# Expert tile assignment laid between attention batches, router weights written right after slots, and the last batch summed and stored in halves

**Profile.** The page is one execution under the profiler, slowest core; times in us unless marked ns, Lnnn a source line. Parts: engine busy times, 40 slices in busy tenths (PEclk is TensorE's granted clock), DMA queues, the critical chain, the costliest instruction groups (busy, mean ns, idle before and its releaser), DMA issues.

```text
span 296.8 us, 7007 instructions
## 1 busy us (share of the span) xinstructions
PE 284.9 (96%) x2215; PEld 266.0 (90%) x2215; DVE 236.9 (80%) x702; ACT 203.1 (68%) x447; POOL 167.1 (56%) x170
## 2 busy tenths in 40 slices
PE   8899799994999999999999999999999999999995
PEld 8677578674999999999999999999999999998993
DVE  4999974877366759898989898989898989865973
ACT  3697578650123447899999999999999988865230
POOL 3357747777777604587555555555555555566800
PEclk9999999999899999999999999999999999999999
DMA  6924734111558821587777887888777777739642
GB/s 201 304 85 141 208 147 128 54 50 56 164 145 256 322 73 40 193 264 251 263 249 244 238 260 246 268 244 263 242 247 258 258 252 256 248 104 390 241 141 71
DMA packets 40532, 59.85 MB, mean 202 GB/s; under 512 B 5360, under 2 KB 24432, under 8 KB 40272
## 3 DMA queue, kind: packets, MB, share of 16 engines
q1 hardware_dynamic: 35696, 49.44, 53.8%
q0 software_dynamic: 4800, 9.97, 9.4%
HBM read 45.24 MB, written 15.17 MB: 203 GB/s over the span
## 4 chain that ended last, share of the span: by engine, by line
PE 82%; DVE 13%; issue 1%; DMA 1%; ACT 1%; POOL 0%; DVEq 0%; POOLq 0%
PE bank L1333 20%; PE bank L1105 12%; PE bank L1106 12%; PE bank L1107 12%; PE bank L1254 4%; PE bank L1308 3%; PE bank L1263 3%; PE bank L1286 3%; PE bank L1177 2%; DVE stats L645 2%; PE bank L1288 2%; PE bank L1277 2%; PE bank L1180 2%; DVE xT_lo L705 1%; DVE wide L662 1%
## 5 line engine op out<-in xcount | busy, mean ns | idle before, releaser
L404 POOL DMA_INDIRECT result<-h_sb,wide x86 | 85.8, 997 | 66.6 <-ACT h_sb L566 52.3
L1105 PE MATMUL bank<-parts_hi,xT_hi 128*128 128x256 f32 x258 | 83.0, 322 | 0.2 <-DVE parts_lo L1021 0.2
L1333 PE MATMUL bank<-down,wide 128*128 128x128 f32 x516 | 78.4, 275 | 0.0
L398 POOL DMA_INDIRECT slot_x<-wide,slot x64 | 62.9, 984 | 25.2 <-issue 17.7
L560 ACT ACTIVATE gate_sb<-bank,down 128x256 f32<-128x256 f32 x129 | 61.1, 474 | 19.2 <-PE bank L1107 18.5
L1107 PE MATMUL bank<-parts_hi,xT_lo 128*128 128x256 f32 x258 | 72.8, 282 | 0.0
L1106 PE MATMUL bank<-parts_lo,xT_hi 128*128 128x256 f32 x258 | 72.6, 281 | 0.0
L1333 PEld LDWEIGHTS bank<-down,wide 128*128 128x128 f32 x516 | 68.2, 191 | 0.3 <-DVE wide L1027 0.2
L1027 DVE SCALAR_TENSOR_TENSOR wide<-bank,down,gate_sb 128x256 f32<-128x256 f32 x129 | 61.7, 478 | 3.5 <-ACT gate_sb L560 1.8
L1105 PEld LDWEIGHTS bank<-parts_hi,xT_hi 128*128 128x128 f32 x258 | 49.2, 191 | 0.6 <-DVE parts_lo L1021 0.6
L1106 PEld LDWEIGHTS bank<-parts_lo,xT_hi 128*128 128x128 f32 x258 | 49.1, 190 | 0.0
(11 more groups left out here) (133 smaller groups left out, 501.6 us busy)
## 6 DMA issues: line engine op xcount, KB each, us to landing
up<-in_expert SPq DMA_DIRECT2D x43, 384.0 KB, 3.3
down<-in_expert SPq DMA_DIRECT2D x43, 259.0 KB, 4.0
wide<-slot_x SPq DMA_DIRECT2D x43, 132.0 KB, 3.1
kT_all<-result SPq DMA_DIRECT2D x4, 512.0 KB, 5.6
v_all<-result SPq DMA_DIRECT2D x4, 512.0 KB, 10.0
out<-x_all SPq DMA_DIRECT2D x8, 256.0 KB, 2.4
slot_x<-in_pads SPq DMA_DIRECT2D x12, 132.0 KB
x_all<-in_x SPq DMA_DIRECT2D x3, 512.0 KB, 6.4
```

What stands on the lines that cost most here:

```text
L398: nc.gpsimd.indirect_dma_start(slot_x, bass.IndirectOffsetOnAxis(ap=slot[:, k, t:t + 1], axis=0), wide[k][:, t, :], None).then_inc(pushed[ ...
L404: nc.gpsimd.indirect_dma_start(result, bass.IndirectOffsetOnAxis(ap=xs_sb[j % ROW_RING][:, s, D:D + 1].bitcast(u32), axis=0), ys_sb[:, j % ...
L1105: mm(dst, w_high, x_high, start=True, stop=False)
L1333: last = mm(bank[u][:, s * D:(s + 1) * D], eact[:, u, c, s * P:(s + 1) * P], e2_sb[j % WEIGHT_RING][:, W_DOWN + c * D:W_DOWN + (c + 1) * D ...
```

**Starting point.**

| what | before |
|---|---|
| measured time, median of 3 | 300.42 us |
| the profiled execution's own time | 298.63 us |
| its span in the profile | 296.8 us |
| PE (TensorE matmul) busy | 284.9 us, 96% |
| DVE (VectorE) busy | 236.9 us, 80% |
| POOL (GpSimd) busy | 167.1 us, 56% |
| low part of batch 4 (DVE xT_lo L705) in the chain of waits | starts at 35.02, 0.61 long |
| first push of group 2 (POOL L398) | starts at 42.09, after 2.96 idle, released by DVE wide L713 |
| last push (POOL L398) | starts at 101.95, 0.96 long |
| last add (DVE x_all L882) | starts at 293.35, 0.69 long |

**Task.**

```
def attn(x):                      # x: layernormed tokens, (8, 512, 128)
    q, k, v = (gelu(x @ W1 + b1) @ W2 + b2 for each of q, k, v)
    scores = tril(q @ k.T) / sqrt(128 * 256)          # no softmax
    return layernorm(scores @ v) * ln_w + ln_b

def ffn(x):                       # geglu(a, g) = a * gelu(g)
    ys = geglu(x @ Ws1 + bs1) @ Ws2 + bs2             # shared expert
    top_val, top_idx = top_k((x @ Wr + br) / 1.5, 2)
    top_w = softmax(top_val)
    yE = geglu(x @ We1[e] + be1[e]) @ We2[e] + be2[e]  # e = 0..11
    return ys + sum over the two chosen e of top_w * yE

xn = layernorm(x)
out = x + attn(xn) + ffn(xn)
```

**Modification.** The assignment is cut up. `count_tiles` and `ended_regions` stay where `assign` was, and the counters of its first two operations now release TensorE into attention. `owners` follows the first `scores_diag`, `ended_tiles` and `begins` lie around batch 0 of attention, and `starts`, whose last operation releases SyncE, behind `states_out` of batch 1. SyncE loads the weights of tiles 0 and 1 ahead of the zero rows, and of tiles 2 to 4 behind them. In routing, `weights(0)`, `weights(1)` and `weights(2)` follow `place` of their group at once, the gap's tanh of group 2 comes one item earlier on ScalarE, and `a_low(4)` moves into `choose_and_root(2, 4)`. At the end, TensorE no longer sums the routed results of batch 7; VectorE adds them between the shared products, the adds of batch 6 move ahead, and batch 7's shared result is made in two banks, added in halves and stored in halves.

```
@@ -57,7 +57,7 @@
 EG = E * GT
 ITEMS = 3 * BATCH
 WARM = 80
-LEAN_AT = {5: 1, 11: 2, 16: 3, 22: 4}
+LEAN_AT = {5: 1, 16: 3, 22: 4}
 
 WEIGHT_RING = 5
 ROW_RING = 8
@@ -79,15 +79,14 @@
 BIAS_AT = {j + 2: b for j, b in SCALE_AT.items()}
 
 EARLIER = AHEAD + 2 * BATCH
-SUMMED = {2: EARLIER + 2, 3: EARLIER + 5, 4: EARLIER + 8, 5: EARLIER + 11, 6: EARLIER + 14, 7: EARLIER + 15}
-
-DOWN_FREE = {5: EARLIER + 5, 6: EARLIER + 8, 7: EARLIER + 11}
-
+SUMMED = {2: EARLIER + 2, 3: EARLIER + 5, 4: EARLIER + 8, 5: EARLIER + 12, 6: EARLIER + 16}
+HALF_SUMMED = (EARLIER + 17, EARLIER + 18)
+
+DOWN_FREE = {5: EARLIER + 5, 6: EARLIER + 8, 7: EARLIER + 12}
 
 POOL_SUMS = (0, 1)
-PE_SUM = 7
-LOADS = (2, 3, 0, 4, 1, 5, 7, 6)
-STORES = (2, 3, 4, 0, 5, 1, 6, 7)
+LOADS = (2, 3, 0, 4, 1, 5, 6, 7)
+STORES = (2, 3, 4, 0, 5, 1, 6)
 
 
 C_ID = 0
@@ -246,6 +245,9 @@
         def batch(ap, b):
             return ap[:, b * TPB:(b + 1) * TPB, :]
 
+        def half(ap, n):
+            return ap[:, n * TPB // 2:(n + 1) * TPB // 2, :]
+
         def tiles_of(g):
             b, n = GROUPS[g]
             return slice(b * TPB, (b + n) * TPB)
@@ -268,6 +270,10 @@
             if b < AHEAD - 1:
                 return bank[2 + b % 2]
             return bank[3 - max(0, b - AHEAD) % 2]
+
+        def last_bank(n):
+
+            return (down_bank(BATCH - 1), bank[1])[n]
 
         def over_tiles(ap):
             return ap.unsqueeze(1).to_broadcast([P, TPB, D])
@@ -335,10 +341,12 @@
                 sp.dma_start(xs_sb[j % ROW_RING], slot_x[rows, :].rearrange("(p s) w -> p s w", s=SUB)).then_inc(e_x[j % ROW_RING], 16)
 
             sp.wait_ge(r_start, 1)
+            load_weights(0)
+            load_weights(1)
             for e in range(E):
                 rows = ds(sp.value_load(pad_at[0:1, e:e + 1], min_val=0, max_val=E * REGION - SLOTS), SLOTS)
                 sp.dma_start(slot_x[rows, :], pads[e * SLOTS:(e + 1) * SLOTS, :]).then_inc(padded, 16)
-            for j in range(WEIGHT_RING):
+            for j in range(2, WEIGHT_RING):
                 load_weights(j)
             sp.wait_ge(padded, 16 * (E + 1))
             for g in range(len(GROUPS)):
@@ -365,9 +373,12 @@
                 else:
                     sp.wait_ge(f_pool, TOP * (POOL_SUMS.index(b) + 1))
                 sp.dma_start(batch(out_tiled, b), batch(x_all, b)).then_inc(stored, 16)
+            for n in range(2):
+                sp.wait_ge(x_add, HALF_SUMMED[n])
+                sp.dma_start(half(batch(out_tiled, BATCH - 1), n), half(batch(x_all, BATCH - 1), n)).then_inc(stored, 16)
             for j in range(EXPERT_TILES - ROW_RING, EXPERT_TILES):
                 sp.wait_ge(e_s[j % ROW_RING], rows_landed(j))
-            sp.wait_ge(stored, 16 * BATCH)
+            sp.wait_ge(stored, 16 * (BATCH + 1))
 
         @block.gpsimd
         def _(pool):
@@ -492,6 +503,8 @@
                 b, n = m // 3, m % 3
                 if n < 2:
                     gelu(m + 1)
+                if m == 10:
+                    lean_of(2)
                 if n == 1 and m + 2 < ITEMS:
                     gelu(m + 2)
                 if m == 0:
@@ -790,13 +803,15 @@
                 counted(g)
                 carried(g)
 
-            def choose_and_root(g, other):
+            def choose_and_root(g, other, between=None):
 
                 logits_out(g)
                 root_half(other)
                 best_values(g)
                 root_guess(other)
                 best_places(g)
+                if between is not None:
+                    a_low(between)
                 root_square(other)
                 chosen(g)
                 root_slope(other)
@@ -828,29 +843,44 @@
             def over_j(ap):
                 return ap.unsqueeze(1).to_broadcast([P, EXPERT_TILES, E])
 
-            def assign():
-
+
+
+            def count_tiles():
                 counts = bank[6 + LAST % 2][:, EG:EG + E]
                 dve.wait_ge(r_rank, LAST + 1)
                 dve.wait_ge(last_in, 16)
-                step(nc.vector.tensor_tensor(pad_at[:, :], counts, base.rearrange("p (e t) -> p e t", t=GT)[:, :, 0], ALU.add))
-                step(nc.vector.tensor_scalar(cnt_i[:, :], counts, float(SLOTS - 1), None, ALU.add))
+                nc.vector.tensor_tensor(pad_at[:, :], counts, base.rearrange("p (e t) -> p e t", t=GT)[:, :, 0], ALU.add).then_inc(r_counted, 1)
+                nc.vector.tensor_scalar(cnt_i[:, :], counts, float(SLOTS - 1), None, ALU.add).then_inc(r_counted, 1)
+                dve.wait_ge(r_counted, 2)
                 step(nc.vector.tensor_scalar(tiles_i[:, :], cnt_i[:, :], SLOTS.bit_length() - 1, None, ALU.arith_shift_right))
                 step(nc.vector.tensor_copy(tiles_f[:, :], tiles_i[:, :]))
                 step(nc.vector.tensor_tensor_scan(tile_end[:, :], ones_e[:, :], tiles_f[:, :], 0.0, ALU.mult, ALU.add))
-                step(nc.vector.tensor_tensor(je(ended), over_j(tile_end[:, :]), je(tile_no), ALU.is_le))
-                step(nc.vector.tensor_reduce(owner_f[:, :], je(ended), AX.X, ALU.add))
-
-            def assign_rows():
-                step(nc.vector.tensor_tensor(je(since), je(ended), over_j(tiles_f[:, :]), ALU.mult))
-                step(nc.vector.tensor_reduce(began_f[:, :], je(since), AX.X, ALU.add))
-                step(nc.vector.tensor_tensor(began_f[:, :], je(tile_no)[:, :, 0], began_f[:, :], ALU.subtract))
-                step(nc.vector.scalar_tensor_tensor(began_f[:, :], owner_f[:, :], float(REGION // SLOTS), began_f[:, :], ALU.mult, ALU.add))
-                step(nc.vector.tensor_scalar(start_at[:, :], began_f[:, :], float(SLOTS), None, ALU.mult))
-
+
+            def ended_regions():
+                settle()
+                begun(nc.vector.tensor_tensor(je(ended), over_j(tile_end[:, :]), je(tile_no), ALU.is_le))
+
+            def owners():
+                settle()
+                begun(nc.vector.tensor_reduce(owner_f[:, :], je(ended), AX.X, ALU.add))
+
+            def ended_tiles():
+                settle()
+                begun(nc.vector.tensor_tensor(je(since), je(ended), over_j(tiles_f[:, :]), ALU.mult))
+
+            def begins():
+                settle()
+                begun(nc.vector.tensor_reduce(began_f[:, :], je(since), AX.X, ALU.add))
+
+            def starts():
+
+                settle()
+                nc.vector.tensor_tensor(began_f[:, :], je(tile_no)[:, :, 0], began_f[:, :], ALU.subtract)
                 step(nc.vector.tensor_scalar(homes_i[:, :], je(tile_no)[:, 0:ROW_RING, 0], tile_end[:, E - 1:E], None, ALU.add))
+                nc.vector.scalar_tensor_tensor(began_f[:, :], owner_f[:, :], float(REGION // SLOTS), began_f[:, :], ALU.mult, ALU.add)
                 step(nc.vector.tensor_scalar(homes_i[:, :], homes_i[:, :], ROW_RING.bit_length() - 1, None, ALU.arith_shift_right))
-                step(nc.vector.tensor_scalar(landed[:, :], homes_i[:, :], float(16 * SUB), None, ALU.mult))
+                nc.vector.tensor_scalar(start_at[:, :], began_f[:, :], float(SLOTS), None, ALU.mult)
+                nc.vector.tensor_scalar(landed[:, :], homes_i[:, :], float(16 * SUB), None, ALU.mult)
                 nc.vector.tensor_scalar(owner_at[:, :], owner_f[:, :], float(E - 1), float(P), ALU.min, ALU.mult).then_inc(r_start, 1)
 
             def shared_product(b, c):
@@ -953,9 +983,9 @@
             carried(0)
             a_low(1)
             a_shifts(2)
-            a_normal(2)
             place(0)
             weights(0)
+            a_normal(2)
             a_stats(3)
             a_normal(3)
             a_moments(3)
@@ -967,21 +997,20 @@
             a_normal(4)
             a_normal(5)
             place(1)
+            weights(1)
             a_low(3)
             values(1)
-            weights(1)
             a_stats(4)
             a_moments(4)
-            choose_and_root(2, 4)
-            a_low(4)
+            choose_and_root(2, 4, between=4)
             values(2)
             place(2)
+            weights(2)
             a_shifts(4)
             a_normal(6)
             a_normal(7)
             a_low(5)
             values(3)
-            weights(2)
             nc.vector.tensor_tensor(lnb_bs2, lnb_bs2, brow[:, R_BS2:R_BS2 + D], ALU.add).then_inc(ln_bias, 1)
             choose(3)
             a_low(6)
@@ -1004,10 +1033,10 @@
                 if b:
                     add_shared(b - 1)
                 if b == 0:
-                    assign()
-                elif b == 1:
-                    assign_rows()
+                    count_tiles()
+                    ended_regions()
             scores_diag(0, 6)
+            owners()
             add_shared(AHEAD - 2)
             scores_diag(1, 0)
 
@@ -1038,10 +1067,16 @@
 
             for b in range(BATCH):
                 states_out(b, PAIRS[b % 3][0])
+                if b == 0:
+                    ended_tiles()
+                elif b == 1:
+                    starts()
                 if 0 < b < BATCH - 1:
                     attention_stats(b - 1)
```

(49 more changed lines are left out.)

**Predicted.** TensorE, busy 96% of the span, was taken to set the end nearly everywhere. The middle's 0.5 us and the end's 1.6 sum to 2.1 us gained, giving 298.3 us, range 294.6 to 301.2.

**Outcome.** The kernel now needs 0.51% more time.

| | before | after |
|---|---|---|
| median of 19 runs | 300.2 us | 301.53 us |
| lowest to highest | 298.6 to 301.46 | 299.7 to 303.51 |
| the profiled execution's own time | 298.63 us | 302.2 us |
| its span | 296.8 us | 300.3 us |

The ratio is 1.0051, with a 95% interval of 1.0026 to 1.0076: the change made the kernel slower by half a per cent. The two profiled executions lie further apart (3.6 us) than the medians (1.3 us); part of that is a slow stretch of TensorE's clock that comes and goes, and is told of at the end.

What follows compares the result with a forecast made beforehand.

Steps and rivals of the forecast that it cites:

- SyncE is released near 79, its list is done near 104, the rows start at about 104.5: Before the first transposes: SyncE, released behind batch 1's states, needs 25 us of issuing; row loads move from 105.98 to 104.5.
- strongest way to slower: SyncE released at 82 or later, rows 1.5 us later than before, middle loses 3: about 302.0 us; no own chance.
- the middle: Attention entry through first transposes: 1.5 of 5 us kept, slow matmuls cost about 1, so 0.5 us gained.
- the end: Batches 6 and 7: TensorE's sums go, VectorE gets two adds; net gain 1.2, with the half store about 1.6 us.
- slow matmuls behind the new wait: At the first rows' transposes: after TensorE's new wait for rows, slow matmuls cost about 1 us.
- TensorE reaches the transposes some 5 us earlier: At the first rows' transposes, before at 108.51: removing the attention entry's wait and slow matmuls brings TensorE some 5 us earlier.
- the scattered pieces: In attention: the cut assignment's pieces delay attention's sums, costing 1 us.
- the earlier low part of batch 4: In routing: moving batch 4's low part earlier gives perhaps 1.5 us more.
- the earlier pushes: Before the row loads: weights written sooner can pull the last push's end, near 103, by some 3 us.
- feared delay of 0.7 us by a crowded VectorE: At the end: two adds, 1.49 us together, come to nearly full VectorE; one delays the last products by about 0.7.

**Why the prediction was wrong.**

**The main cause.** The cut assignment took away TensorE's wait of 3.8 us at the entry into attention and released SyncE 9.5 us later, and the second decided. SyncE needs 24 us to issue 12 writes of zero rows and 10 loads of weights (82.74 to 106.96 after; about the same before, from 73.30 to 97.15), and the first tile's rows stand behind them. Before, that list was done 9 us before the rows could be issued, 7.9 of them a wait for the pushes to land, and so it was hidden. After, it ended last: the row loads were issued at 107.95, landed in time for TensorE to go on at 112.40, and TensorE, at its place by 105.7, stood still for 6.68 us. With only the row loads moved ahead of the weights of tiles 2 to 4 that wait was 1.71 us and the kernel took 295.32 us; with only SyncE's release moved back to its early place it was 2.67 us and 295.66 us. The changed kernel takes 301.53, the one before 300.2 to 300.6. Either of two small moves turns half a per cent of loss into 1.5 to 1.9% of gain. By ratios the early release is worth 6.0 us; the traces show 4.0 of them as a shorter wait, 0.6 as less slow work on the first tile behind it and 0.6 as less delay inside attention; the rest was not followed.

**Forecast: SyncE is released near 79, its list is done near 104, the rows start at about 104.5.** The mechanism was right, and the step that failed is this size. The release came at 81.7, because VectorE runs `starts` only behind the states of batch 1 and has `begins` ahead of them. The list took the 25 us forecast and ended at 107, and the rows started at 107.95. That is 3.5 us on the one chain that ended last. The forecast named this as its strongest way to slower (release at 82 or later, about 302.0 us), and this is what happened; but it gave the case no chance of its own, and its range ended below it, at 301.2. That its 302.0 lies so near the measured time is in part luck: the middle lost 4.7 to 5.0 us where it reckoned 3, and the end gave 3.0 where it reckoned 1.6.

**Left out: how long the rows take to land.** The forecast took over the 2.5 us between the row loads and the transposes of the kernel before (105.98 to 108.51). They came 4.45 us after their issue (107.95 to 112.40), with three tiles' weights issued just ahead of them and the DMA engines 88% busy from 106 to 112; with the rows ahead of those weights it was 2.1 us (104.77 to 106.88), and with the old routing order, where the last weights had been issued 2.9 us ahead of the rows, 2.3 us (108.72 to 111.01). So the place in the list costs twice, once in issuing and once in landing: another 1.9 us over the forecast. The Trainium skill says in "DMA: Bandwidth & Descriptors", section "Issuing engines are not separate DMA queues", that issuing from several engines saves only the sequencer's time, "which is usually small relative to the DMA itself". This case differs: here 24 us of issuing decided the time.

**Forecast: slow matmuls behind the new wait cost about 1 us.** They cost 1.95: the offset between the two traces grows from 3.9 us at the first tile's transposes to 5.8 at the second's. The granted clock was 0.81 from 106 to 112, while TensorE stood still, and 0.50 from 112 to 116, and the 512-column matmuls there start 0.43 us apart, where they start 0.23 us apart at 1.00; that is TensorE at 1.2 and at 2.4 GHz. By the Trainium skill, "TensorE: Matmul & The Clock Gate", section "What's actually happening", the array has just these two clocks and activity releases the faster one; the trace agrees: once TensorE was at work again the faster spacing came back, at 116.5.

**Forecast: TensorE reaches the transposes some 5 us earlier.** It was there 2.8 us earlier (105.7 against 108.51), because this execution was already 2.1 us behind ahead of attention. Between the shared product of batch 0 and that of batch 2 it gained 5.1 us (from 2.1 behind to 3.0 ahead), which is the 3.8 us of wait and the slow matmuls behind it, less what the scattered pieces cost. That part held; the pieces cost 0.6 us where 1 was forecast (this stretch took 35.05 us, and 34.46 with the whole assignment in one piece but TensorE released as early). The 1.5 us expected from the earlier low part of batch 4 did not come: the low part was used 1.2 us sooner (34.44 against 35.67), and then TensorE waited 1.79 us for batch 2's values, which VectorE makes behind the same root steps that had held the low part.

```profile
36.88 1.10 PE L1224 MATMUL bank<-h_sb,w_sb 128*128 128x512 f32 x2 [1.79 <-DVE v_all L731]
```

One wait was traded for the next. Nor did the earlier pushes count: with the assignment put back in one piece, the new routing order on top of the new end brought the last push forward by 4.0 us and gave 297.51 us, against 297.67 for the new end alone; in neither did TensorE wait for the rows.

**Forecast: the middle gives 0.5 us, the end 1.6.** The end gave 3.0 us on its own (297.67 against 300.64 us, with an interval of 2.3 to 4.8; 2.3 in the traces: 1.9 from the first matmul of batch 6's shared result to the last add, 0.4 from the last add to the end of the span). The feared delay of 0.7 us by a crowded VectorE did not come: it finished the last product at 295.41, as TensorE was ending the previous batch's matmuls, and the 32 matmuls ran as one. The middle lost 4.7 to 5.0 us, by the difference between the changed kernel's ratio of 1.0051 and the 0.9894 with the assignment put back, or the 0.9883 of the new end alone.

**What to carry to other kernels.**

An operation that releases two engines has two deadlines: before it is laid into gaps of a later stage, follow each released engine to what it must have finished, and count the issuing engine's list of DMAs as work (here 12 writes took 15.4 us, a third of it for reading row numbers into registers, and each tile's two weight loads 1.6 us to issue). Put what the next stage needs first at the front of that list, and what it needs later behind it. Removing a wait at one place is worth only the slack at the next: write down for each input of the next stage when it is ready, not only for the engine that waits now.

**What was not expected of the hardware.**

TensorE's clock does not fall in every execution of the same order of work. Behind 1.5 to 1.8 us of idle time near 35 us the granted clock from 36 to 44 us was 0.79 in the changed kernel and 1.00 in the kernel before; but it was also 0.79 or 0.80 in two kernels with the old routing order there (idle 1.54 us) and 1.00 in one with the new order (idle 1.71 us). With the clock at 1.00 TensorE came to the shared product of batch 0 at 66.58 us with the old order and at 66.86 with the new; when the clock fell, it came at 67.93 and 68.23 with the old order and at 68.20 to 68.72 with the new. So of the 2.1 us by which the changed kernel's trace is behind there, about 1.9 go with the fallen clock (1.3 to 1.9 in the five executions that show it) and about 0.3 with the order. One execution's trace charged the routing order with all of it, and the run with that order undone showed that it was not so. Why the clock falls in one execution and not in another these runs do not show.

```profile
36.00:44.00 8.00, 7.92 (x43) 5.81 (x43) 6.30 (x40) 5.24 (x11) 4.13 (x5) 1.00 0.53 194
```

```profile
36.00:44.00 8.00, 7.12 (x31) 5.72 (x32) 4.76 (x17) 4.48 (x9) 5.68 (x6) 0.79 0.74 248
```

Both lines are from the busy times by stretch (start and end, length, busy us of PE, PEld, DVE, ACT and POOL with their instructions, granted clock, DMA share, GB/s), the first of the kernel before, the second of the kernel after. The time in which the pushes land also varied: from the end of the last push on GpSimd to the first row load it was 3.1 us before, 3.2 with the new end alone, 3.8 with SyncE released early, 4.6 with the old routing order in the changed kernel and 5.3 with the assignment put back in one piece, and in each of these SyncE's list had ended 2.9 us or more before the row loads. What makes that difference was not tried.
